# Every engine's steps in a new order: one loop body of an audio tower on five queues

**Profile.** The page is one execution under the profiler, slowest core; times in us unless marked ns, Lnnn a source line. Parts: engine busy times, 40 slices in busy tenths (PEclk is TensorE's granted clock), DMA queues, the critical chain, the costliest instruction groups (busy, mean ns, idle before and its releaser), DMA issues.

```text
span 1503.8 us, 41269 instructions
## 1 busy us (share of the span) xinstructions
PE 1250.9 (83%) x9633; PEld 725.9 (48%) x9633; DVE 1325.0 (88%) x10235; ACT 896.1 (60%) x4105; POOL 958.7 (64%) x1850
## 2 busy tenths in 40 slices
PE   4779998898889888987888888898799879888873
PEld 2433464554545464554446455454545545463343
DVE  4248899999999999999989989899998999899895
ACT  2466657567575656757565675757557575655532
POOL 4427577676757667575766857576675757656452
PEclk7867577768678677768857777687766778675555
DMA  2000000000000000000000000000000000000000
GB/s 51 11 6 2 3 11 3 4 8 5 9 4 10 3 6 10 4 9 4 11 5 4 10 4 9 5 10 3 6 8 6 4 3 5 3 4 4 4 3 7
DMA packets 22351, 10.49 MB, mean 7 GB/s; under 512 B 13839, under 2 KB 21951, under 8 KB 22080
## 3 DMA queue, kind: packets, MB, share of 16 engines
q1 hardware_dynamic: 21456, 7.30, 2.0%
q10 hardware_dynamic: 624, 0.30, 0.1%
HBM read 4.58 MB, written 3.01 MB: 5 GB/s over the span
## 4 chain that ended last, share of the span: by engine, by line
DVE 46%; PE 26%; ACT 10%; issue 9%; POOL 7%; SPq 1%; DVEq 1%; ACTq 0%; POOLq 0%; DMA 0%
DVE idx L1404 14%; DVE val L1402 8%; DVE scores L1407 7%; PE bankM L1168 5%; DVE cr L1471 3%; PE bankQ L1108 3%; DVE oh L1417 3%; PE bankS L1131 2%; PE bankS L1132 2%; DVE best L1469 2%; POOL std L561 2%; POOL cs L595 2%; DVE ol L1427 1%; DVE masked L1357 1%; ACT sq_junk L815 1%
## 5 line engine op out<-in xcount | busy, mean ns | idle before, releaser
L1404 DVE FIND_INDEX8 idx<-val,scores 124x8 uint16<-124x64 f32 x1536 | 304.5, 217 | 0.0
L1402 DVE MAX8 val<-scores 124x8 f32<-124x64 f32 x1536 | 210.9, 208 | 7.7 <-ACT scores L836 6.8
L1168 PE MATMUL bankM<-wl,oh 128*128 128x16 f16 x5952 | 163.3, 173 | 47.6 <-DVE wl L1436 47.6
L1168 PEld LDWEIGHTS bankM<-wl,oh 128*128 128x128 f16 x5952 | 160.6, 101 | 64.4 <-issue 41.1
L829 ACT ACTIVATE ns_junk<-bankQ 124x32 f32<-124x32 f32 x768 | 138.5, 276 | 39.2 <-PE bankQ L1121 39.2
L1417 DVE TENSOR_SCALAR oh<-eh 128x992 f16<-128x992 int16 x384 | 133.5, 417 | 24.3 <-ACT eh L877 24.3
L1407 DVE MATCH_REPLACE8 scores<-val,scores 124x64 f32<-124x64 f32 x768 | 151.5, 207 | 0.0
L569 POOL TENSOR_TENSOR qscale<-nmx,power 124x16 f32<-124x16 f32 x48 | 139.6, 2908 | 18.3 <-DVE nmx L1381 18.1
L829 ACT ACTIVATION_READ_ACCUMULATOR ns_junk<-bankQ 124x1 f32 x768 | 138.8, 289 | 0.0
L1131 PE MATMUL bankS<-wgk,hnT 128*124 128x512 f32 x192 | 123.5, 729 | 0.4 <-ACT std9T L822 0.4
L1132 PE MATMUL bankS<-bias9k,std9T 9*124 9x512 f32 x192 | 122.9, 723 | 0.0
(11 more groups left out here) (188 smaller groups left out, 3294.5 us busy)
## 6 DMA issues: line engine op xcount, KB each, us to landing
x_in<-in_x SPq DMA_DIRECT2D x16, 93.8 KB
x_in<-in_x SPq DMA_DIRECT2D x16, 62.5 KB
out<-o_sb SPq DMA_DIRECT2D x16, 62.0 KB
out<-o_sb SPq DMA_DIRECT2D x16, 61.0 KB
out<-o_sb SPq DMA_DIRECT2D x16, 60.5 KB
x_in<-in_x SPq DMA_DIRECT2D x16, 31.0 KB
conv_w<-in_L_tok_kernel ACTq DMA_DIRECT2D x2, 128.0 KB, 2.9
fwq_in<-in_L_ffn_Wq SPq DMA_DIRECT2D x1, 256.0 KB
```

The lines of the kernel that those rows point to most:

```text
L1168: last = e.matmul(coef[:, g, :, :], oh[:, k, g, :, :].rearrange("p v t -> p (v t)"), wl[:, part, k, :, TG * g:TG * (g + 1)], start=k + par ...
L1402: last = v.max(out=v_[:, hd, s, best8], in_=src[:, hd, s, :])
L1404: last = v.max_index(out=i_[:, hd, s, best8], in_max=v_[:, hd, s, best8], in_values=src[:, hd, s, :])
```

**Old kernel.**

| | before |
|---|---|
| median of 3 runs | 1508.41 us (1504.94 to 1510.56) |
| the profiled execution | 1505.68 us, span 1503.8 us |
| VectorE (DVE) busy | 1325.0 us, 88% |
| TensorE (PE) busy | 1250.9 us, 83%; mean granted clock 0.714 |
| GpSimd (POOL) busy | 958.7 us, 64% |
| ScalarE (ACT) busy | 896.1 us, 60% |
| VectorE busy from 800 to 900 us | 95.16 us |
| VectorE waits for the attention sum in PSUM (res), 300 to 1300 us | 6.5 us, 12 times |

**Reference program.**

```python
def _L0_tok_ref(x, kernel, bias):          # 9 taps, 367 outputs, 128 features
    ...
    wnorm = jnp.sqrt(jnp.maximum(wsq, 0.0))
    scale = jnp.where(wnorm < 1.0, 1.0, 1.0 / (wnorm + EPS))[..., None]
    conv = jax.lax.conv_general_dilated(x, kernel, ...)
    ...
    return jax.nn.relu(y + bias)           # y: tanh of conv * scale

def _L0_attn_ref(x, Wq, bq, Wk, bk, Wo, bo, gamma, beta):
    ...
    scores = jnp.einsum('btd,bsd->bts', q, k) / jnp.sqrt(jnp.float32(dk))
    for w in FENETRES:                     # 24, 168, 180
        s = jnp.where(band[None, :, :], scores, jnp.float32(-1000000000.0))
        attn = jax.nn.softmax(s, axis=-1)
        acc = acc + jnp.einsum('bts,bsd->btd', attn, x)
    out = (acc / 3) @ Wo + bo              # then x + out, layer norm, gamma, beta
    ...

def _L0_ffn_ref(hidden_states, ...):       # 8 heads, 64 keys a half, the best 16
    ...
    sc0, ix0 = jax.lax.top_k(s0, K)
    sc1, ix1 = jax.lax.top_k(s1, K)
    cs = (sc0[..., :, None] + sc1[..., None, :]).reshape(b, s, H, K * K)
    fs, pos = jax.lax.top_k(cs, K)
    w = jax.nn.softmax(fs, axis=-1)
    inner = jnp.einsum('bsd,bshkd->bshk', hidden_states, down)
    act = jax.nn.gelu(inner, approximate=False)
    out = jnp.einsum('bshk,bshko->bso', act * w, up)

h = _L0_tok_ref(x, ...)
h = h + _L0_attn_ref(_layernorm(h), ...)
h = h + _L0_ffn_ref(_layernorm(h), ...)
```

**Change tried.** The whole diff:

```diff
--- before.py
+++ after.py
@@ -624,17 +624,11 @@
 
 
             def body(c):
-                do(rank_sums, c + -1, 2, 0)
-                do(rank_sums, c + -1, 2, 1)
+                do(p1_sbias, c + 1, 1)
+                do(normalise, c + -1, 2)
+                do(q_std, c, 1)
                 do(q_scale, c, 0)
-                do(rank_sums, c + -1, 2, 2)
-                do(p1_sbias, c + 1, 0)
-                do(p1_sbias, c + 1, 1)
-                do(select, c + -1, 2)
-                do(q_std, c, 1)
-                do(normalise, c + -1, 2)
                 do(p1_sbias, c + 1, 2)
-                do(p1_xb, c + 1)
                 do(rank_sums, c, 0, 0)
                 do(rank_sums, c, 0, 1)
                 do(rank_sums, c, 0, 2)
@@ -647,18 +641,24 @@
                 do(p1_h, c + 1)
                 do(rank_sums, c, 1, 0)
                 do(p1_rstd, c + 1, 2)
+                do(p1_norm, c + 2)
                 do(rank_sums, c, 1, 1)
-                do(p1_norm, c + 2)
-                do(q_scale, c, 2)
+                do(rank_sums, c, 1, 2)
                 do(p1_h0, c + 2)
                 do(q_std, c + 1, 0)
                 do(p1_rstd, c + 2, 0)
                 if at(c, -2):
                     other_masks()
                     setup_ffn()
-                do(rank_sums, c, 1, 2)
+                do(q_scale, c, 2)
                 do(select, c, 1)
                 do(normalise, c, 1)
+                do(p1_xb, c + 2)
+                do(rank_sums, c, 2, 0)
+                do(rank_sums, c, 2, 1)
+                do(p1_sbias, c + 2, 0)
+                do(rank_sums, c, 2, 2)
+                do(select, c, 2)
 
 
             run(pool, start, body, lambda: None)
@@ -882,69 +882,69 @@
 
             def body(c):
                 do(p1_diag, c + 1, 0)
+                do(cell_exp, c + -1, 2)
                 if not at(c, 0):
                     do(q_scores, c, 0)
+                do(q_squares, c, 1)
                 do(p1_probs, c + 1, 1)
-                do(best_exps, c + -1, 2)
-                do(q_squares, c, 1)
+                do(weight_high, c + -1, 2)
                 do(p1_attnT, c + 1, 0)
-                do(weight_high, c + -1, 2)
+                do(p1_diag, c + 1, 1)
+                do(cells_T, c + -1, 2)
                 do(p1_axT, c + 1, 0)
-                do(p1_diag, c + 1, 1)
                 do(q_stdT, c, 1)
                 do(p1_probs, c + 1, 2)
-                do(p1_xT, c + 2)
-                do(cells_T, c + -1, 2)
                 do(index_floats, c, 0)
                 do(p1_attnT, c + 1, 1)
                 do(merged_weights, c + -1, 2)
+                do(p1_diag, c + 1, 2)
+                do(p1_xT, c + 2)
                 do(q_norms, c, 1)
-                do(p1_axT, c + 1, 1)
-                do(p1_diag, c + 1, 2)
                 do(cell_exp, c, 0)
                 do(best_exps, c, 0)
                 do(q_scores, c, 1)
+                do(p1_axT, c + 1, 1)
                 do(p1_attnT, c + 1, 2)
                 do(weight_high, c, 0)
                 do(p1_axT, c + 1, 2)
+                do(q_squares, c, 2)
+                do(cells_T, c, 0)
                 if at(c, -1):
                     copy_keys()
-                do(q_squares, c, 2)
                 do(p1_ln, c + 1, 1)
+                do(q_stdT, c, 2)
                 if at(c, -1):
                     copy_products()
-                do(cells_T, c, 0)
-                do(q_stdT, c, 2)
                 do(merged_weights, c, 0)
                 do(q_norms, c, 2)
                 do(p1_ln, c + 1, 2)
-                do(cell_exp, c, 1)
                 do(p1_convT, c + 2)
+                do(index_floats, c, 1)
                 do(p1_hnT, c + 1)
-                do(index_floats, c, 1)
                 do(p1_tanh, c + 2)
-                if at(c, -2):
-                    copy_weights()
                 do(q_scores, c, 2)
                 do(q_squares, c + 1, 0)
                 do(best_exps, c, 1)
+                if at(c, -2):
+                    copy_weights()
+                do(cell_exp, c, 1)
                 do(q_stdT, c + 1, 0)
-                if at(c, -1):
-                    q_scores(c + 1, 0)
                 do(p1_ln, c + 2, 0)
                 do(q_norms, c + 1, 0)
                 do(p1_xlT, c + 2)
                 do(weight_high, c, 1)
                 do(q_gelu, c + 1, 0)
-                do(index_floats, c, 2)
                 do(p1_qk, c + 2)
                 do(q_gelu, c + 1, 1)
+                if at(c, -1):
+                    q_scores(c + 1, 0)
                 do(cells_T, c, 1)
                 do(q_gelu, c + 1, 2)
                 do(merged_weights, c, 1)
                 do(q_gelu, c + 1, 3)
                 do(p1_probs, c + 2, 0)
-                do(cell_exp, c, 2)
+                do(index_floats, c, 2)
+                do(best_exps, c, 2)
 
 
             run(act, start, body, lambda: None)
@@ -1178,33 +1178,33 @@
 
 
             def body(c):
+                do(turn_cells, c + -2, 2)
                 do(p1_ax, c, 0)
                 do(q_turn_std, c + -1, 1)
+                do(experts_out, c + -2, 1)
+                do(p1_turn_attn, c, 1)
+                do(q_second, c + -1, 1)
+                do(merge_cells, c + -2, 2)
                 do(p1_turn_x, c + 1)
-                do(experts_out, c + -2, 1)
+                do(q_score, c + -1, 1)
                 do(p1_wo, c, 0)
-                do(turn_cells, c + -2, 2)
-                do(p1_turn_attn, c, 1)
-                do(merge_cells, c + -2, 2)
-                do(q_second, c + -1, 1)
                 do(p1_ax, c, 1)
-                do(q_score, c + -1, 1)
-                do(p1_wo, c, 1)
                 do(p1_turn_attn, c, 2)
                 do(scatter, c + -2, 2)
+                do(p1_wo, c, 1)
                 do(p1_ax, c, 2)
                 do(q_product, c + -1, 2)
                 do(p1_wo, c, 2)
+                do(turn_cells, c + -1, 0)
                 do(experts_out, c + -2, 2)
-                do(turn_cells, c + -1, 0)
                 if at(c, 0):
                     key_products()
                 do(p1_conv, c + 1)
                 do(q_turn_std, c + -1, 2)
-                do(p1_sum_sq, c + 1)
                 if at(c, -1):
                     turn_weights()
                 do(merge_cells, c + -1, 0)
+                do(p1_sum_sq, c + 1)
                 do(q_second, c + -1, 2)
                 do(q_score, c + -1, 2)
                 do(p1_turn_hn, c)
@@ -1212,11 +1212,11 @@
                 do(q_product, c, 0)
                 do(scatter, c + -1, 0)
                 do(q_turn_std, c, 0)
+                do(q_second, c, 0)
                 if at(c, 0):
                     q_score(c, 0)
-                do(q_second, c, 0)
+                do(experts_out, c + -1, 0)
                 do(p1_turn_xl, c + 1)
-                do(experts_out, c + -1, 0)
                 do(q_inner, c, 0)
                 do(p1_project, c + 1)
                 do(turn_cells, c + -1, 1)
@@ -1230,8 +1230,8 @@
                     do(q_score, c, 0)
                 do(q_product, c, 1)
                 do(p1_turn_attn, c + 1, 0)
+                do(scatter, c + -1, 1)
                 do(p1_scores, c + 1, 2)
-                do(scatter, c + -1, 1)
 
 
             run(pe, start, body, lambda: None)
@@ -1491,13 +1491,14 @@
 
 
             def body(c):
+                if at(c, -1):
+                    key_norms()
                 do(choose, c + -1, 0, 3)
-                do(low_weights, c + -2, 2)
+                do(q_guard, c + -1, 1)
                 do(mark, c + -1, 0)
                 do(sum_exps, c + -1, 0)
-                do(q_guard, c + -1, 1)
+                do(rank, c + -1, 1, 0, 0)
                 do(invert_sums, c + -1, 0)
-                do(rank, c + -1, 1, 0, 0)
                 do(rank, c + -1, 1, 0, 1)
                 do(product, c + -2, 2)
                 do(rank, c + -1, 1, 0, 2)
@@ -1510,88 +1511,87 @@
                 do(finish, c + -2, 2)
                 do(rank, c + -1, 1, 1, 1)
                 do(rank, c + -1, 1, 1, 2)
+                do(p1_stats, c, 2)
+                do(p1_moments, c, 2)
+                do(p1_wsq, c + 1)
+                do(one_low, c + -1, 0)
                 do(rank, c + -1, 1, 1, 3)
-                do(p1_stats, c, 2)
-                do(p1_wsq, c + 1)
-                do(p1_moments, c, 2)
+                do(p1_shift, c, 2)
                 do(one_high, c + -1, 0, 0)
-                do(p1_shift, c, 2)
                 do(one_high, c + -1, 0, 1)
-                do(one_low, c + -1, 0)
+                do(p1_tscale, c + 1)
+                do(low_weights, c + -1, 0)
                 do(q_guard, c + -1, 2)
                 do(choose, c + -1, 1, 0)
-                do(p1_tscale, c + 1)
-                if at(c, -1):
-                    key_norms()
-                do(low_weights, c + -1, 0)
                 do(choose, c + -1, 1, 1)
                 do(choose, c + -1, 1, 2)
```

(47 more changed lines are left out.)

**Forecast.** VectorE was taken to set the pace, busy some 95%. Two waits less the mask's new one, 19.3 + 14.5 - 12 = 22 us in 1000, gave 30 us over about 1400, plus 3 us for res: 1475 us, range 1453 to 1502.

**After the run.** The edit saved 3.2% of the run time.

| | before | after |
|---|---|---|
| median | 1508.38 us (4 runs) | 1458.29 us (4 runs, 1457.35 to 1462.87) |
| ratio of after to before | | 0.9676, 95% interval 0.9649 to 0.9703 |
| span of the profiled execution | 1503.8 us | 1456.3 us |
| VectorE busy | 1325.0 us, 88% | 1332.5 us, 91% |
| VectorE idle (span less busy) | 178.8 us | 123.8 us |

The kernel is 3.2% faster, and VectorE did not get less to do: its busy time grew by 7.5 us. Its idle time fell by 55.0 us, and 55.0 - 7.5 is the 47.5 us by which the span shrank.

What follows compares the result with a forecast made beforehand.

Steps and rivals of the forecast that it cites:

- VectorE paces the kernel: Whole kernel, steady state: VectorE sets the pace, being busy for some 95% of the time.
- only its idle time can be won: VectorE, steady state: a new order can only win back its idle time, more than half of it two waits.
- the index copy of tile 2 is in the way: ScalarE: kT's copy stands behind the index copy; moving that to the body's end brings kT up to 3.11 us earlier.
- the two waits would go: VectorE, once a batch each: waits for softmax sums (19.3 us in 1000) and expert digits (14.5 us) would be covered.
- the new wait of the mask for the scores: VectorE's earlier mask may wait about 1 us a batch for the first attention scores; 12 us in 1000 subtracted.
- `res`: VectorE's wait for res, 6.5 us in 1000, may shrink as tile 2's low weights are formed earlier; 3 us added.
- The ends of the program were priced like its middle: Whole run: the steady state's gain of 22 us in 1000 was taken over about 1400 us, giving 30 us.
- The sum of 33 us: Whole run: 30 us from the two waits less the mask's new wait, and 3 us for the wait for res.
- The danger that I named: Four lists shift at once; GpSimd and VectorE's earlier mask and guard make new 4 us waits a batch: about 1525 us.

**Why the prediction held, and where its sum was wrong.**

**The main cause: VectorE, which sets the pace, no longer stands still for the results of its own late mask.** The mask is the step that takes the attention scores out of PSUM, adds the window and finds the maximum. In the stretch from 300 to 1300 us VectorE is busy 97% where it was busy 94%. Before, it waited once a batch for the softmax sums of the attention's first tile (19.3 us in 1000) and once for the expert digits (14.5 us). Both results are formed on TensorE and ScalarE only after VectorE has masked the first attention scores. With the mask ahead of the last rank step and the choice of tile 2, some 4 us of VectorE's own work cover that chain, and the two waits measure 1.5 us together. Put the mask alone back and the kernel takes 1523.99 us instead of 1458.29 us, with both waits back (20.9 us for the sums, 19.9 us for the digits). Moving the mask is not the whole of the 50 us, though: with the mask and the index copy that has to make way for it moved, and nothing else but one scaling on GpSimd, only 21 us are won, because VectorE then waits 20.0 us in 1000 for the scores. The other 29 us come with the rest of the new order.

**That VectorE paces the kernel** held: its idle time is 55.0 us less. **That only its idle time can be won** did not hold strictly, as its busy time depends on the order too. For the same 10235 instructions it is 1325.0 us before and 1332.5 us after, 1317.9 us with VectorE's new list on the others' old ones, and 1350.9 us with VectorE's old list (but for the mask) among the others' new ones.

**That the index copy of tile 2 is in the way** held only as half of a pair. ScalarE stood 3.11 us a batch before that copy. With the copy moved alone (and one scaling on GpSimd, to make room) the kernel took 1508.62 us, no change. With the mask moved as well, it took 1487.08 us against 1507.88 us of the kernel before.

**That the two waits would go** held: 33.8 us were put in the sum and 32.3 us went.

**The term that was wrong is the new wait of the mask for the scores.** I put 1 us a batch, 12 us in 1000, and let the rest of the change add next to nothing. With only the copy and the mask moved that wait is 20.0 us; in the kernel as changed it is 3.3 us (2.6 for the scores, 0.7 for issue). So the two moves are worth less than I summed, and the remaining order, which I took for neutral, is worth more than they are: 29 us from 1487.08 to 1458.29. For `res` I added 3 us over the whole run; the wait shrank by 4.8 us in 1000. A wait of 5.6 us in 1000 that no semaphore ended, ahead of a choose step, is in neither term; it stays with the two moves (5.5 us) and is gone in the kernel after.

**The ends of the program were priced like its middle.** I took the 22 us in 1000 of the steady state over 1400 us. In ten batches of the middle 27.1 us are won; in the six at the start and the end 20.4 us, more than the 16 us that six batches would give at the middle's rate. With the copy and the mask alone the ends gain 1.9 us (profiled executions, with some 3 us of noise). Which step of the remaining order wins there is not shown, nor what part TensorE's granted clock has in it, which was 0.72 before and 0.76 after up to the first of the ten batches.

The sum of 33 us stood against 50 us measured; the time lay within the range, in its lower part. That it came so near is in part luck: what the sum priced measured 21 us, and the 29 us of the rest were forecast only as 3 us for `res`.

**What the remaining order does** is shown in part. It takes away the mask's wait for the scores, and either side's new lists do that: VectorE's new list alone, on the others' old lists, brings it to 5.0 us in 1000, the others' new lists with VectorE's old one (but for the mask) to 4.1 us. Each has a price that the other side takes away. The first takes 1484.79 us, because 19.8 us of waiting for GpSimd's norm of the convolution come up. The second takes 1506.16 us: VectorE is idle 31.9 us less than before, but busy 25.9 us more, and waits 13.9 us in 1000 for GpSimd's sums of the cells. The second half of the gain needs both. That GpSimd's norm, now ahead of the sums of tile 1's upper half, is the step that answers to VectorE's new list is read from those waits and was not run by itself. Moving ScalarE's exponential of the cells, which looked like the reason, changed nothing (1489.54 us with the two moves; 1461.57 us when it alone was put back in the kernel after).

**The danger that I named**, four lists that shift at once and make new waits, is real but does not come up in the whole change: new waits of 14 to 20 us in 1000 appear when one list is new and the others are old, and the largest new one in the kernel after is some 4 us.

**What to carry to other kernels.**

When each engine runs a fixed list, find the engine that sets the pace, and for each of its waits go back to the last thing that it did itself for that result; move that step ahead of work that does not depend on it, and look which step of another list has to make way first. A stall on another engine is worth nothing until the pacing engine asks sooner: in the kernel after, ScalarE still waits 42.3 us in 1000 for the indices that it copies. Judge such a reordering as a whole: one step taken from a matched set lost more here (66 us) than the set gains (50 us). Count busy time as well as waits, as an order can take from one and give to the other.

**What the runs showed of the hardware.**

VectorE and GpSimd slow each other, and the order decides who pays. GpSimd's sum over the convolution's squares before and after (300 to 1300 us):

```profile
L501 POOL TENSOR_TENSOR sq_win<-sq_pairs 128x367 f32<-128x367 f32 x11 | 37.7, 3425 | 0.9
```

```profile
L501 POOL TENSOR_TENSOR sq_win<-sq_pairs 128x367 f32<-128x367 f32 x11 | 8.8, 797 | 0.9
```

The same instruction takes 3425 ns in the old order and 797 ns in the new one. In the old one it lay from 809.66 to 813.08 us beside VectorE's `oh` and `ol`, and the first `oh` had started 0.07 us ahead of it. VectorE pays elsewhere; its rows before and after:

```profile
L1417 DVE TENSOR_SCALAR oh<-eh 128x992 f16<-128x992 int16 x272 | 94.9, 418 | 14.5 <-ACT eh L877 14.5
L1436 DVE TENSOR_TENSOR wl<-wm,ol 128x992 f16<-128x992 f16 x68 | 42.6, 667 | 0.0
```

```profile
L1417 DVE TENSOR_SCALAR oh<-eh 128x992 f16<-128x992 int16 x288 | 115.1, 464 | 0.0
L1436 DVE TENSOR_TENSOR wl<-wm,ol 128x992 f16<-128x992 f16 x72 | 48.0, 706 | 0.0
```

`oh` went from 418 to 464 ns: 288 times 46 ns is 13 us in 1000 that the new order gives back. Most of it is one `oh` a batch that takes up to 1178 ns: it lies beside GpSimd's third sum over the squares, which starts just ahead of it:

```profile
787.01 0.95 POOL L502 TENSOR_TENSOR sq_win<-sq_win,xT_sq 64x367 f32<-64x367 f32 x1
787.07 2.15 DVE L1417 TENSOR_SCALAR oh<-eh 128x992 f16<-128x992 int16 x4
```

The rest lies beside GpSimd's index sums (from 843.56 us on), which pay as well: 297 ns each before, 435 after. In the run with VectorE's old list among the others' new ones, `wl` took 900 ns: 46 of the 68 overlap an instruction of GpSimd and take 1013 ns, the other 22 take 665 ns.

The Trainium skill says in "SBUF — State Buffer", section "Who interferes with whom", that the two engines share one pair of ports, held for a whole instruction by whichever comes first, and that `tensor_scalar` in a two-port mode and `tensor_tensor` with both inputs in SBUF contend with GpSimd, the latter with its reads. The traces agree with the outcome: GpSimd's sum stretched from 797 to 3425 ns where `oh` had started first, one `oh` to 1178 ns where GpSimd had, and `wl`, which has two SBUF inputs, went from 667 to 900 ns. Which port was held is not shown by them.

The second point: statistics directly followed by their moments cost VectorE a wait of about 0.18 us each time (6.0 us in 1000, 34 times); before, other work stood between two of the three pairs, and it was 2.1 us.
